# Causal masking of the transposed scores: selections on GpSimd in place of a mask matmul on TensorE

**Profiler page.** One profiled execution on the slowest core, in us unless ns is written; L12 is line 12 of the kernel. 1 busy time (PEld: TensorE's weight loads), 2 busy tenths in 40 slices (PEclk: granted clock), 3 DMA queues, 4 the chain that ended last, 5 costly groups with the idle time before them and its releaser, 6 DMA issues.

```text
span 324.3 us, 6965 instructions
## 1 busy us (share of the span) xinstructions
PE 275.7 (85%) x2076; PEld 206.2 (64%) x2076; DVE 202.3 (62%) x621; ACT 158.8 (49%) x462; POOL 157.5 (49%) x154
## 2 busy tenths in 40 slices
PE   6999999889988997968647159999999999999970
PEld 3575677457645674746422048888888888778860
DVE  4397785888677957651332015777667779990186
ACT  3457296329832874334522025666666665790000
POOL 2710000005455445436677703777887878888200
PEclk9699999999999999589985959999999999999996
DMA  7880599999999929972494524899999999766872
GB/s 216 272 280 3 147 340 333 368 359 239 272 295 314 275 92 307 315 198 84 116 334 144 152 77 117 173 205 176 162 163 158 174 159 150 96 68 77 221 239 97
DMA packets 63657, 64.61 MB, mean 199 GB/s; under 512 B 5069, under 2 KB 60562, under 8 KB 63632
## 3 DMA queue, kind: packets, MB, share of 16 engines
q1 hardware_dynamic: 52928, 49.07, 54.3%
q0 software_dynamic: 10704, 15.24, 24.7%
HBM read 35.93 MB, written 28.84 MB: 200 GB/s over the span
## 4 chain that ended last, share of the span: by engine, by line
PE 48%; DVE 16%; issue 14%; ACT 7%; DMA 7%; another core or an unknown queue 5%; SPq 1%; POOL 1%; ACTq 0%; DVEq 0%; POOLq 0%
PE bank L1274 9%; PE bank L1288 5%; PE bank L950 5%; PE bank L1265 3%; PE bank L1010 3%; DMA sum<-stage 2%; PE bank L1026 2%; PE bank L1024 2%; PE bank L981 2%; DMA arena<-sum 2%; PE bank L962 2%; DVE rmax L1417 2%; DVE arena L1654 2%; PE bank L978 2%
## 5 line engine op out<-in xcount | busy, mean ns | idle before, releaser
L600 POOL DMA_INDIRECT slot_rows<-stage x48 | 47.6, 991 | 40.6 <-issue 5.9
L1274 PE MATMUL bank<-arena,stage 128*128 (+1 forms) x256 | 55.1, 339 | 10.2 <-ACT stage L851 9.9
L1274 PEld LDWEIGHTS bank<-arena,stage 128*128 128x128 f32 x256 | 41.9, 197 | 11.5 <-ACT stage L851 10.2
L634 POOL DMA_INDIRECT sum<-kz,stage x26 | 40.3, 1549 | 11.4 <-issue 4.8
L1288 PE MATMUL bank<-arena,stage 96*128 (+1 forms) x128 | 40.2, 396 | 0.0
L851 ACT ACTIVATE stage<-bank 128x256 f32<-128x256 f32 x64 | 24.4, 382 | 30.7 <-remote 17.2
L1612 DVE SCALAR_TENSOR_TENSOR stage<-stage,bank 128x96 f32<-128x96 f32 x64 | 16.2, 253 | 32.1 <-ACT stage L861 23.9
L1417 DVE TENSOR_REDUCE rmax<-bank 128x2 f32<-128x512 f32 (+1 forms) x48 | 30.7, 685 | 6.2 <-PE bank L981 5.7
L634 POOL DMA_INDIRECT sum<-stage x17 | 26.3, 1545 | 6.5 <-issue 4.1
L589 POOL COPY stage<-slot_idx 128x16 uint32<-128x16 uint32 x2 | 0.4, 196 | 57.3 <-DVE slot_idx L1501 57.3
L950 PE MATMUL bank<-arena 128*128 128x512 f32 (+1 forms) x64 | 25.2, 518 | 2.9 <-ACT arena L664 2.9
(11 more groups left out here) (200 smaller groups left out, 591.4 us busy)
## 6 DMA issues: line engine op xcount, KB each, us to landing
slot_rows<-zero_row SPq DMA_DIRECT2D x8, 1040.0 KB, 12.0
stage<-slot_rows SPq DMA_DIRECT2D x64, 130.0 KB
arena<-in_gate_up SPq DMA_DIRECT2D x10, 768.0 KB
arena<-in_down SPq DMA_DIRECT2D x5, 768.0 KB
sum<-zero_row SPq DMA_DIRECT2D x3, 1152.0 KB, 12.8
arena<-sum SPq DMA_DIRECT2D x12, 256.0 KB, 5.5
arena<-in_gate_up SPq DMA_DIRECT2D x2, 864.0 KB
arena<-in_wmod SPq DMA_DIRECT2D x1, 1024.0 KB, 6.4
```

The lines of the kernel that those rows point to most:

```text
L600: pool.indirect_dma_start(slot_rows, bass.IndirectOffsetOnAxis(ap=idx[:, t, k:k + 1], axis=0), src[:, t, :], None, bounds_check=last_slot, ...
L634: pool.indirect_dma_start(sums[a], where, ye_ring[e % RING], None, compute_op=ALU.add).then_inc(added[a], 16)
L1274: last = mm(bank[2 + q % 2][:, 0:GU + 1], xeT[:, q % 2, k * CAP:(k + 1) * CAP], expert_w[:, s - 1, k * (GU + 1):(k + 1) * (GU + 1)], start ...
```

**Timings so far.**

| | before |
|---|---|
| median of three runs | 326.05 us |
| profiled execution | 326.15 us, span 324.3 us |
| PE (TensorE matmul) busy | 275.7 us (85%), 2076 matmuls |
| DVE (VectorE) busy | 202.3 us (62%) |
| ACT (ScalarE) busy | 158.8 us (49%) |
| POOL (GpSimd) busy | 157.5 us (49%), 154 instructions |
| mean granted TensorE clock | 0.932 of full speed |
| chain that ended last | PE 48%, DVE 16%, issue 14%, ACT 7%, DMA 7% |

**Computes.**

```python
scores = jnp.einsum('bhqd,bhkd->bhqk', Q, K) / scale
causal = jnp.tril(jnp.ones((S, S), dtype=bool))
scores = jnp.where(causal, scores, jnp.float32(-jnp.inf))
attn = jax.nn.softmax(scores, axis=-1)
out = jnp.einsum('bhqk,bhkd->bhqd', attn, V)
```

**Modification.** GpSimd runs two selections for each group of heads of a joined round, one on each of the two diagonal blocks (four heads x 128 queries of fp32, so 128x512 each), in place in `probT`. `pv` waits for them by a new semaphore in place of the exponentials' own. The identity-times-mask products of `attend` are gone, and the first score matmul of a chunk opens the bank. The last sequence's own attention keeps its mask products.

```diff
+            def clear_future(c, g):
+
+                for kt in range(TPB):
+                    pool.wait_ge(a_exp, 12 * c + 3 * g + 2 + kt)
+                    block = (probT[:, g % 2, 0:4 * S].rearrange("p (h q) -> p h q", q=S)[:, :, 0:P] if kt == 0 else
+                             probT[:, g % 2, 4 * S:4 * SC].rearrange("p (h q) -> p h q", q=P))
+                    nc.gpsimd.affine_select(block, block, [[0, 4], [1, P]], ALU.is_ge, 0.0, base=0,
+                                            channel_multiplier=-1).then_inc(g_causal, 1)
+
             def beside(b, n):
                 c = b + 1
                 it = b + 2
-                if n in (1, 2, 3):
-                    pool.wait_ge(p_s2, 12 * c + 5 + 2 * n)
+                if n in (1, 2):
+                    clear_future(c, n + 1)
                 elif n == 4:
                     pool.wait_ge(p_pv, 4 * c + 4)
...
             def scatter(b):
                 src, idx = rows_of(b), slots_of(b)
+                if b < B - 2:
+                    for g in range(2):
+                        clear_future(b + 1, g)
                 wait_rows_free(pool, b)
                 pool.wait_ge(a_rows, b + 1)
...
+            for g in range(4):
+                clear_future(0, g)
             for b in range(B - 1):
                 scatter(b)
...
                 def pv(g):
                     if g == 0:
                         pe.wait_ge(v_rank, b + 1)
-                    pe.wait_ge(a_exp, 12 * b + 3 * g + 3)
+                    pe.wait_ge(g_causal, 8 * b + 2 * g + 2)
...
                         view = bk[:, 0:len(heads) * w].rearrange("p (h q) -> p h q", q=w)
-                        mm(view[:, :, 0:P], identb, maskTb[:, None, :].broadcast_to([P, len(heads), P]),
-                           start=True, stop=False, skip_group_check=True)
                         for i, h in enumerate(heads):
                             mm(view[:, i, :], kz[:, h, kt * P:(kt + 1) * P], qT[:, h // 2, kt * P:S],
-                               start=False, stop=False, skip_group_check=True)
+                               start=i == 0, stop=False, skip_group_check=True)
```

More of the change, by code:

```diff
@@ L253, in adaln_moe_program @@
         a_exp = sem("probs_ready")
+        g_causal = sem("probs_beyond_query_cleared")
         p_pv = sem("pv_done")
```

**Estimate beforehand.** ScalarE's exponentials were taken to pace the joined rounds' attention. Delays of 1.0 + 2 x 1.8 less 0.3 us gave +4.3 us; with some absorbed by slack, +3.9 us, 329.9 us, between 325.0 and 334.0.

**Outcome.** Change in run time: +11.1%.

The changed kernel took 359.76 us (median of 12 runs, 357.83 to 363.17), against 324.35 us for the kernel before (12 runs, 321.51 to 327.43). The ratio is 1.111, with a 95% interval of 1.106 to 1.116: 35 us slower. A ratio and its interval leave out executions more than 1.5% above the fastest of their kernel, and a median does not, so that the two can differ by up to 1%. The prediction was 329.9 us with a range to 334.0.

The account below looks back on a forecast made before the run.

Parts of the forecast that it names:

- pv(3) starts about 1.0 us later in the first round.: First joined round, after the last exponential: two selections queue on GpSimd and delay the round's last product by about 1.0 us.
- I estimate 0.7 us: Time of one GpSimd selection of 128x512, estimated with a 128x520 GpSimd copy of 0.61 us as reference.
- Selections between the last exponential and pv(3), and GpSimd's DMAs among them: 1.0, 1.8 and 1.8 us.: End of each round's attention: last product 1.0 us later in the first round, 1.8 us in the other two, behind DMAs.
- In the attention of a joined round the exponentials on ScalarE set the pace.: Joined rounds' attention: six exponentials back to back in 3.56 us pace it, and TensorE waits for ScalarE at the end.
- The mask products give back 0.1 us a round.: Of 1.7 us of TensorE mask products a round, only the one ahead of the first exponential counts: 0.1 us.
- The strongest way to the other side: TensorE's issue paces the rounds, selections hide, mask products' 5.2 us return: 320.9 us; faster by over 1% given 0.12.

**Why the prediction was wrong.**

The prediction said 329.9 us, 325.0 to 334.0; the kernel took 359.8 us, against 324.4 us before.

The main cause of the measured outcome: GpSimd's prologue ends with a wait for the zero fills of the slots and sums, which land just ahead of 71.5 us, and the change puts the first round's selections, and with them TensorE's product of probabilities and V, behind that wait. TensorE stood still for 31 us. With the wait moved behind these selections the kernel took 327.0 us instead of 359.8; with that wait alone given to TensorE, in the kernel before and without any selection, it took 354.3 us instead of 324.5.

Here `pv(g)` is the product of group g's probabilities and V, and `pv(3)` the last one of a round.

- **"pv(3) starts about 1.0 us later in the first round."** This is the step that failed, and the wait for the fills, which the sum left at nothing, is what it missed. It assumed that GpSimd stands free in the first round and counted only from the last exponential. GpSimd had no instruction there in the trace because it was blocked: its next one, at 73.34 us, was named as waiting for the slot indices of VectorE, since these came last, but the fills had landed only shortly before. The last was issued at 58.4 us, and those of the sums took 11.5 to 12.9 us to land. The wait stood in the source, above the line that the change added. The first round grew by 32.8 us, not by 1.0.
- **"I estimate 0.7 us" for a selection of 128x512.** About right: 0.66 us on average in the changed kernel, 0.71 us with the wait moved.
- **Selections between the last exponential and pv(3), and GpSimd's DMAs among them: 1.0, 1.8 and 1.8 us.** The selections are on the path, and the sizes are near. From a round's first exponential to the copy behind `pv(3)`, the kernel with the wait moved took 1.5, 1.9 and 2.0 us longer than the kernel with neither mask products nor selections. That the DMAs make the difference between 1.0 and 1.8 us is not borne out, and that the 1.8 us came out is partly luck: `pv(3)` waited 1.72 us for the selections in the first round of the moved wait, where no DMA stands among them, and still 1.97 and 1.73 us in the other two rounds when all selections were put ahead of the DMAs. In all, the selections cost 7.5 us by the medians (327.0 against 319.5 us with the mask products gone and no selections) and 12.5 us by the ratios. In the traces they cost 7.8 us from the first exponential to the table load, of which 5.3 us lie ahead of that copy. The forecast for this term was 4.6 us.
- **"In the attention of a joined round the exponentials on ScalarE set the pace."** Wrong for the first two groups. Six exponentials in 3.56 us are 0.59 us each, while the last three, with 1.57 us, show ScalarE's own 0.52 us. The difference was TensorE's mask products. Without them six took 3.04 us.
- **The mask products give back 0.1 us a round.** Mis-sized: with them gone alone the kernel was 5.0 us faster by the medians (7.2 us by the ratio, 3.6 to 10.8), where 0.3 us was forecast. In the traces it was 4.4 us from the first exponential to the table load, and 2.4 us of it ahead of the copy behind `pv(3)`; most of the rest fell where the granted clock differed as well (1.00 against 0.90).
- **"The strongest way to the other side": the mask products' 5.2 us come back whole, and the selections hide behind other products.** The 5.0 us that came back without selections are close to the first half, though the interval is wide. The second half did not happen: the selections did not hide.

Without the inherited wait the two errors of size would nearly have cancelled: +7.5 and -5.0 us by the medians, where +4.6 and -0.3 us were forecast, and a time of 327.0 us, inside the range. That would have been luck in part. With the wait, the time is 26 us above the upper bound.

Two smaller terms. While TensorE stood still its granted clock fell: 0.52 of full speed on average between 43 and 71 us in the changed kernel, which is the lower of the two levels, 1.2 GHz, for nearly all of that stretch. The Trainium skill, "TensorE: Matmul & The Clock Gate", Part 1, gives 1.2 GHz as the clock of an idle array; the trace agrees, with 0.52. The first `pv` behind the wait took 1.51 us where it takes 0.86 us at 2.4 GHz. An estimate of what this cost is 1.7 us: the attention of the first round took 43.0 us against 11.0 us with the wait moved, and `pv(0)` waited 31.0 against 0.65 us.

And the stretch from table load to the end was 5.7 us shorter in the changed kernel's profiled execution. In the profiled executions of the other kernels it does not follow the change either: 152.9 in the kernel before, 152.5 with the wait alone, 150.2 with the wait moved, 147.3 without mask products, 147.8 with the selections first. The long ones have a wait of 15.9 to 17.2 us at ScalarE's first copy of the experts for something that the profile does not show. It was not followed up.

**What to carry to other kernels.**

Before an engine gets new work on the critical path, read its program from the insertion point upwards, and ask of each wait when it is really satisfied. An idle engine in the trace is not a free one; only the last of several waits is named, so an early one that used to be hidden shows nowhere until work is put behind it. Here one moved line is worth 31 to 33 of 35 us. And when an engine is said to set the pace, compare the pitch of its instructions in that place (0.59 us) with its pitch where nothing is in its way (0.52 us): the gap belongs to another engine.

**What the runs showed of the hardware.**

Some operations of VectorE and GpSimd take longer where the two run side by side. VectorE's subtraction into `q_split` and `k_split` (128x512) takes 0.69 us in the kernel before:

```profile
112.75 0.69 DVE L1401 TENSOR_TENSOR arena<-arena 128x512 f16<-128x512 f32 x1
```

With GpSimd's wait for the fills moved behind the first round's selections, in the second joined round:

```profile
79.43 0.69 DVE L1413 TENSOR_TENSOR arena<-arena 128x512 f16<-128x512 f32 x1
80.15 2.14 DVE L1414 TENSOR_TENSOR arena<-arena 128x512 f16<-128x512 f32 x1
82.22 0.68 DVE L1413 TENSOR_TENSOR arena<-arena 128x512 f16<-128x512 f32 x1
82.93 2.06 DVE L1414 TENSOR_TENSOR arena<-arena 128x512 f16<-128x512 f32 x1
```

GpSimd in the same stretch:

```profile
80.52 1.22 POOL L559 TENSOR_SCALAR_AFFINE_SELECT arena<-arena 128x512 f32<-128x512 f32 x2
81.91 1.28 POOL L612 DMA_INDIRECT slot_rows<-stage  x1 [0.17 <-issue]
83.21 1.22 POOL L559 TENSOR_SCALAR_AFFINE_SELECT arena<-arena 128x512 f32<-128x512 f32 x2
```

The two long operations, 1.4 us above the others, lie over GpSimd's pairs of selections, 1.22 us each. The one from 82.22 us lies over the issue of the indirect DMA and took its usual 0.68 us. So in this round VectorE lost about as long as the selections ran, and that issue, 0.97 us in most places, took 1.28 us. It is not so everywhere. In the first round of the same kernel one such subtraction took 1.00 us, and the pair of selections beside it 1.71 us and not 1.22 us. With all selections ahead of GpSimd's DMAs the two subtractions took 0.91 and 1.00 us in the second round, and the pair beside them 1.77 us: there each engine lost a part. The Trainium skill, "GPSIMD Engine Reference", section 1, names contention with VectorE instructions that have two SBUF inputs, as this subtraction has; the trace agrees, with 2.14 against 0.69 us. All this is read from traces and not isolated by a run of its own. VectorE's delay may be part of the 1.4 us that the second round lost behind the copy: from there to the next round's first exponential it took 24.7 us, against 23.3 us without selections.
